# Scatter and messages one pair further back, residual and bias added in PSUM, normalisation split over two engines

### What is the reference?

```python
# 1250 nodes, 20000 edges sorted by dst, 128 features, 50 edge features, fp32
C = 0.5 * (cos(edge_weight * (PI / 10)) + 1) * (0 <= edge_weight <= 10)
h = gelu(edge_attr @ f_w0 + f_b0)
h = gelu(h @ f_w1 + f_b1)
h = gelu(h @ f_w2 + f_b2)
h = gelu(h @ f_w3 + f_b3)
msg = (x @ lin1_w)[src] * (h * C[:, None])
agg = segment_sum(msg, dst, num_segments=1250)
out = gelu(agg @ lin2_w + lin2_b) @ lin_w + lin_b
result = layernorm(x + out)
```

### Which lines change?

In the loop, the scatter of a pair is issued two pairs after it instead of one, and its messages are made one pair later, behind the bias additions of the next pair. `pre4` and `h4` get four group slots instead of two. The fourth layer's matmuls get an explicit wait on the bias addition that read the PSUM bank before. The messages still free the gather slots, and the ring still has eight groups. In the node stage the bias `lin_b` and `x` (by a matmul of `xT` with an identity) are put into the output banks before the last windows have been added, and `lin` accumulates on them; the load of `x_nodes`, `x_plus_b` and `resid` are gone. The pieces are two, four and four chunks. Statistics are read from PSUM, and the middle piece is normalised on ScalarE.

```diff
-        pre4 = sb("pre4", [TILE, 2, TILES_PER_GROUP, FEAT])
-        h4 = sb("h4", [TILE, 2, TILES_PER_GROUP, FEAT])
+        pre4 = sb("pre4", [TILE, 4, TILES_PER_GROUP, FEAT])
+        h4 = sb("h4", [TILE, 4, TILES_PER_GROUP, FEAT])
...
+        pieces = ((0, 2), (2, 6), (6, NODE_CHUNKS))
         node_bank = (ps1[0], ps1[1], ps23[0])
-        out_bank = (ps4[0], ps4[1], ps23[1])
+        out_bank = (ps23[1], ps4[0], ps4[1])
...
-                    if k == EDGE_SLOTS:
-
-                        sp.dma_start(x_sb[:, 0:FULL_CHUNKS, :],
-                                     x_nodes[0:FULL_CHUNKS * TILE, :].rearrange("(c p) f -> p c f", p=TILE))\
-                            .then_inc(late_loaded, 16)
...
+            act.dma_start(w_node_sb[:, :, :], w_node).then_inc(late_loaded, 16)
+            act.dma_start(row_lin_b_sb[:, :], row_lin_b).then_inc(late_loaded, 16)
...
+            node_gelu(0)
+            node_gelu(1)
+            node_gelu(2)
+            root(0)
+            root(1)
+            act.wait_ge(shift_done, 1)
+            c0, c1 = pieces[1]
+            for c in range(c0, c1):
+                last = nc.scalar.activation(normed[:, c, :], out_bank[1][0:TILE, (c - c0) * FEAT:(c - c0 + 1) * FEAT],
+                                            ACT.Identity, bias=shift[:, c:c + 1], scale=rstd[:, c:c + 1])
+            last.then_inc(normed_done[1], 1)
+            root(2)
+            act.wait_ge(normed_done[2], 1)
+            act.dma_start(out[FULL_CHUNKS * TILE:NODES, :], normed[0:REST, FULL_CHUNKS, :]).then_inc(out_stored, 16)
...
-                        if k > 0:
-                            scatter(g - 2)
+                        if k > 1:
+                            scatter(g - 4)
...
                         pe.wait_ge(act3_done, r * GROUPS + g + 1)
+                        pe.wait_ge(bias4_done, r * GROUPS + bias4_credit + g - 1)
...
-                scatter(GROUPS - 2)
-                scatter(GROUPS - 1)
...
+                for g in range(GROUPS - 4, GROUPS):
+                    scatter(g)
+
+            pe.wait_ge(late_loaded, 32)
+            pe.wait_ge(bias4_done, passes * GROUPS + bias4_credit)
+            for k, (c0, c1) in enumerate(pieces):
+                nc.tensor.matmul(out_bank[k][0:TILE, 0:(c1 - c0) * FEAT], ones[0:1, :],
+                                 row_lin_b_sb[:, 0:(c1 - c0) * FEAT], start=True, stop=False)
+                for c in range(c0, c1):
+                    nc.tensor.matmul(out_bank[k][0:TILE, (c - c0) * FEAT:(c - c0 + 1) * FEAT],
+                                     xT_sb[:, c * TILE:(c + 1) * TILE], ident[:, :], start=False, stop=False)
...
-                                            start=True, stop=True)
+                                            start=False, stop=(c == c1 - 1))
                 last.then_inc(node3_done, 1)
...
+                for k in range(PAIRS):
+                    add_bias4(k)
+                    if k > 0:
+                        weigh_onehot(k - 1)
+                        messages(k - 1)
+                    if k > 1:
+                        add_windows(k - 2)
+                weigh_onehot(PAIRS - 1)
+                add_windows(PAIRS - 2)
+                messages(PAIRS - 1)
+                add_windows(PAIRS - 1)
...
-                ln_chain(nc.vector.tensor_tensor(
-                    resid[:, c0:c1, :], x_plus_b[:, c0:c1, :],
-                    out_bank[k][0:TILE, 0:(c1 - c0) * FEAT].rearrange("p (c f) -> p c f", f=FEAT), ALU.add))
                 for c in range(c0, c1):
-                    last = nc.vector.bn_stats(stats[:, c, :], resid[:, c, :])
+                    last = nc.vector.bn_stats(stats[:, c, :], out_bank[k][0:TILE, (c - c0) * FEAT:(c - c0 + 1) * FEAT])
...
+            variance(0)
+            variance(1)
+            invert(0)
+            invert(1)
+            c0, c1 = pieces[1]
+            nc.vector.scalar_tensor_tensor(
+                shift[:, c0:c1].rearrange("p (c o) -> p c o", o=1), mean_var[:, c0:c1, 0:1], -1.0,
+                rstd[:, c0:c1].rearrange("p (c o) -> p c o", o=1), ALU.mult, ALU.mult).then_inc(shift_done, 1)
+            variance(2)
+            normalise(0)
+            invert(2)
+            normalise(2)
```

More of the change, by code:

```diff
@@ L51, in gathers_a_pass, with gnn_layer @@
     return gathers_before(GROUPS - GATHER_SLOTS + slot)
-def gnn_layer(nc, lin1_xT, x_nodes, srcT, edge_tables, dst_groups, edge_attrT, w_mlp, w_node, biases, row_biases, out):
+def gnn_layer(nc, lin1_xT, srcT, edge_tables, dst_groups, edge_attrT, w_mlp, w_node, biases, row_b3, row_lin_b, out):
     fp32 = mybir.dt.float32
@@ L73, in gnn_layer @@
         biases_sb = sb("biases_sb", [FEAT, 4])
-        row_biases_sb = sb("row_biases_sb", [TILE, 2, FEAT])
+        row_b3_sb = sb("row_b3_sb", [TILE, FEAT])
+        row_lin_b_sb = sb("row_lin_b_sb", [1, 4 * FEAT])
         xf_sb = sb("xf_sb", [TILE, NODE_CHUNKS, FEAT])
@@ L92, in gnn_layer @@
         span = sb("span", [GROUPS, 1])
-        ident = sb("ident", [GROUPS, GROUPS])
+        ident = sb("ident", [TILE, TILE])
         ones = sb("ones", [GROUPS, TILE])
@@ L118, in gnn_layer @@
         nodeT = sb("nodeT", [FEAT, NODES_PAD])
-        resid = sb("resid", [TILE, NODE_CHUNKS, FEAT])
-        x_plus_b = sb("x_plus_b", [TILE, NODE_CHUNKS, FEAT])
         stats = sb("stats", [TILE, NODE_CHUNKS, 6])
         mean_var = sb("mean_var", [TILE, NODE_CHUNKS, 2])
+        eps = sb("eps", [TILE, 1])
         std = sb("std", [TILE, NODE_CHUNKS])
-        eps = sb("eps", [TILE, 1])
         rstd = sb("rstd", [TILE, NODE_CHUNKS])
+        shift = sb("shift", [TILE, NODE_CHUNKS])
         normed = sb("normed", [TILE, NODE_CHUNKS, FEAT])
@@ L189, in gnn_layer @@
         std_done = sem("std_done")
-        normed_done = sem("normed_done")
+        shift_done = sem("shift_done")
+        normed_done = [sem(f"normed_done_{k}") for k in range(3)]
         l1_credit = 2 * EDGE_SLOTS
@@ L194, in gnn_layer @@
         agg_credit = 2
+        bias4_credit = 2
         block = ctx.enter_context(nc.Block())
@@ L222, in _ @@
                                      edge_attrT[k, b, :, 0:n]).then_inc(edge_loaded[k % EDGE_SLOTS], 16)
-                    if k == EDGE_SLOTS:
-                        sp.dma_start(x_sb[:, 0:FULL_CHUNKS, :],
-                                     x_nodes[0:FULL_CHUNKS * TILE, :].rearrange("(c p) f -> p c f", p=TILE))\
-                            .then_inc(late_loaded, 16)
-                        sp.dma_start(x_sb[0:REST, FULL_CHUNKS, :], x_nodes[FULL_CHUNKS * TILE:NODES, :])\
-                            .then_inc(late_loaded, 16)
-                        sp.dma_start(w_node_sb[:, :, :], w_node).then_inc(late_loaded, 16)
             out_rows = out[0:FULL_CHUNKS * TILE, :].rearrange("(c p) f -> p c f", p=TILE)
-            for k, (c0, c1) in enumerate(chunk_cuts):
-                sp.wait_ge(normed_done, k + 1)
+            for k, (c0, c1) in enumerate(pieces):
+                sp.wait_ge(normed_done[k], 1)
                 full = min(c1, FULL_CHUNKS)
                 sp.dma_start(out_rows[:, c0:full, :], normed[:, c0:full, :]).then_inc(out_stored, 16)
-            sp.dma_start(out[FULL_CHUNKS * TILE:NODES, :], normed[0:REST, FULL_CHUNKS, :]).then_inc(out_stored, 16)
-            sp.wait_ge(out_stored, 64)
+            sp.wait_ge(out_stored, 16 * (len(pieces) + 1))
         @block.gpsimd
@@ L314, in _, with node_gelu, root @@
                         rows, tiles = rows_of(g), tiles_of(g)
-                        act.wait_ge(bias4_done, r * GROUPS + g + 1)
-                        gelu(h4[0:rows, b, 0:tiles, :], pre4[0:rows, b, 0:tiles, :], None, act4_done)
-            for k, (n0, n1) in enumerate(node_cuts):
+                        act.wait_ge(bias4_done, r * GROUPS + bias4_credit + g + 1)
+                        gelu(h4[0:rows, g % 4, 0:tiles, :], pre4[0:rows, g % 4, 0:tiles, :], None, act4_done)
+            def node_gelu(k):
+                n0, n1 = pieces[k][0] * TILE, pieces[k][1] * TILE
                 act.wait_ge(node2_done, k + 1)
                 gelu(nodeT[:, n0:n1], node_bank[k][:, 0:n1 - n0], 3, node_gelu_done)
-            for k, (c0, c1) in enumerate(chunk_cuts):
+            def root(k):
+                c0, c1 = pieces[k]
                 act.wait_ge(var_done, k + 1)
@@ L341, in _ @@
             pe.wait_ge(diag_ready, 2)
-            nc.tensor.matmul(ps_agg[0][0:TILE, 0:2 * GROUPS], ones[:, :],
+            nc.tensor.matmul(ps_agg[0][0:TILE, 0:2 * GROUPS], ones[0:GROUPS, :],
                              diag[:, :, :].rearrange("p a g -> p (a g)"), start=True, stop=True).then_inc(rows_ready, 1)
@@ L394, in _, with lin2, lin @@
                         last.then_inc(l4_done, 1)
-                scatter(GROUPS - 2)
-                scatter(GROUPS - 1)
-            pe.wait_ge(late_loaded, 48)
+                for g in range(GROUPS - 4, GROUPS):
+                    scatter(g)
+            pe.wait_ge(late_loaded, 32)
```

(70 more changed lines are left out.)

7 lines of the change are left out of this document (2 added, 5 removed).

### Where does the old version spend its time?

One profiled execution on the slowest core, in us unless ns is written; L12 is line 12 of the kernel. 1 busy time (PEld: TensorE's weight loads), 2 busy tenths in 40 slices (PEclk: granted clock), 3 DMA queues, 4 the chain that ended last, 5 costly groups with the idle time before them and its releaser, 6 DMA issues.

```text
span 313.9 us, 3086 instructions
## 1 busy us (share of the span) xinstructions
PE 206.5 (66%) x916; PEld 129.2 (41%) x916; DVE 105.0 (33%) x225; ACT 108.9 (35%) x173; POOL 156.6 (50%) x165
## 2 busy tenths in 40 slices
PE   5394026319777957892787796097859597899560
PEld 4133023017444543561544463063436255567340
DVE  6500040005143241650514451141432414554345
ACT  2252001024335433440543551153434345455140
POOL 2377777703755756677274577436547475000000
PEclk9669555556979979796697999569797989999786
DMA  5572222100212212022121221112022121000002
GB/s 182 166 212 76 51 55 55 51 23 21 76 33 69 78 33 76 26 78 50 43 76 32 72 68 52 41 44 78 25 68 56 28 55 38 11 2 0 0 0 82
DMA packets 12546, 17.92 MB, mean 57 GB/s; under 512 B 3382, under 2 KB 7660, under 8 KB 12530
## 3 DMA queue, kind: packets, MB, share of 16 engines
q0 software_dynamic: 5024, 10.25, 12.5%
q1 hardware_dynamic: 7024, 7.00, 7.3%
q10 hardware_dynamic: 482, 0.48, 0.5%
HBM read 16.43 MB, written 1.28 MB: 56 GB/s over the span
## 4 chain that ended last, share of the span: by engine, by line
PE 46%; another core or an unknown queue 29%; issue 12%; DVE 7%; ACT 3%; DVEq 1%; DMA 1%
PE ps_even L382 6%; PE ps_agg_even L363 6%; PE ps_odd L391 6%; PE ps_agg_odd L363 5%; PE ps_even L391 5%; PE ps_even L355 4%; PE ps_odd L382 4%; PE ps_even L374 3%; PE ps_odd L374 3%; ACT h L285 2%; DVE message L514 2%; DMA lin_xT_sb<-in_lin_xT 1%; PE ps_even L401 1%; DVEq L479 1%
## 5 line engine op out<-in xcount | busy, mean ns | idle before, releaser
L259 POOL DMA_INDIRECT gathered<-xf_dram,src_idx x157 | 154.8, 986 | 110.1 <-issue 56.9
L285 ACT ACTIVATE h<-ps_even,biases_sb 128x512 f32<-128x512 f32 x60 | 41.0, 684 | 64.1 <-remote 24.8
L363 PE MATMUL ps_agg_even<-onehot,message 128*128 128x64 f32 x160 | 23.9, 297 | 50.2 <-issue 25.4
L285 ACT ACTIVATE h<-ps_odd,biases_sb 128x512 f32<-128x512 f32 (+1 forms) x60 | 39.8, 663 | 44.8 <-PE ps_odd L382 19.4
L283 ACT ACTIVATE h<-pre 128x512 f32<-128x512 f32 (+1 forms) x40 | 24.8, 621 | 70.7 <-DVE pre L505 59.3
L363 PEld LDWEIGHTS ps_agg_even<-onehot,message 128*128 128x128 f32 x160 | 22.1, 210 | 64.1 <-DVE message L514 33.0
L391 PE MATMUL ps_even<-w_mlp_sb,h 128*128 128x128 f32 x160 | 24.6, 300 | 15.6 <-ACT h L285 15.6
L391 PEld LDWEIGHTS ps_even<-w_mlp_sb,h 128*128 128x128 f32 x160 | 20.6, 201 | 30.9 <-ACT h L285 23.4
L391 PE MATMUL ps_odd<-w_mlp_sb,h 128*128 128x128 f32 (+1 forms) x154 | 23.4, 300 | 14.2 <-ACT h L285 14.2
L505 DVE TENSOR_TENSOR pre<-ps_even,row_biases_sb 128x512 f32<-128x512 f32 x20 | 13.8, 692 | 53.6 <-remote 17.1
L363 PEld LDWEIGHTS ps_agg_odd<-onehot,message 128*128 128x128 f32 (+1 forms) x154 | 26.0, 238 | 12.8 <-issue 12.7
(11 more groups left out here) (78 smaller groups left out, 126.5 us busy)
## 6 DMA issues: line engine op xcount, KB each, us to landing
edge_in<-in_edge_attrT SPq DMA_DIRECT2D x39, 100.0 KB
gathered<-xf_dram,src_idx POOLq DMA_INDIRECT x157
x_sb<-in_x_nodes SPq DMA_DIRECT2D x1, 576.0 KB
xf_dram<-xf_sb SPq DMA_DIRECT2D x2, 256.0 KB
out<-normed SPq DMA_DIRECT2D x2, 256.0 KB
lin_xT_sb<-in_lin_xT SPq DMA_DIRECT2D x1, 369.0 KB, 4.5
lin_xT_sb<-in_lin_xT SPq DMA_DIRECT2D x1, 320.0 KB, 3.0
w_mlp_sb<-in_w_mlp ACTq DMA_DIRECT2D x1, 256.0 KB, 4.3
```

Of the source, the lines that this page charges most:

```text
L259: nc.gpsimd.indirect_dma_start(out=gathered[0:rows_of(g), g % GATHER_SLOTS, t, :], out_offset=None, in_=xf_dram[:, :], in_offset=bass.Indi ...
L285: nc.scalar.activation(out_ap, in_ap, GELU, bias=biases_sb[:, layer:layer + 1]).then_inc(done, 1)
L363: last = nc.tensor.matmul(ps_agg[b][:, 0:WINDOW], message[0:rows, g % MESSAGE_SLOTS, t, :], onehot[0:rows, (g // 2) % 2, b * TILES_PER_GRO ...
```

### What were the times without the change?

| | before |
|---|---|
| median of three runs | 318.27 us |
| profiled execution, its own time | 315.72 us |
| span of the profile | 313.9 us |
| TensorE matmul busy | 206.5 us (66%) |
| VectorE busy | 105.0 us (33%) |
| ScalarE busy | 108.9 us (35%) |
| GpSimd busy | 156.6 us (50%) |
| mean granted TensorE clock | 0.816 |

### Did it help?

The edit cost 10.8% of the run time.

| | before | after |
|---|---|---|
| median | 319.59 us (10 runs, 315.88 to 325.09) | 355.30 us (10 runs, 349.11 to 359.17) |
| ratio to before | | 1.108, 95% interval 1.099 to 1.117 |
| profiled execution, its own time | 315.72 us | 354.56 us |
| span of the profile | 313.9 us | 352.7 us |
| VectorE busy | 105.0 us | 97.7 us |

What follows compares the result with a forecast made beforehand. It held that VectorE's unseen wait before the odd bias addition, and the gathers, keep most of the loop's lost time. Its sum was 318.3 - 8.5 + 3 - 3.5 = 309.3 us; it predicted 309 us, range 296 to 320 us.

Steps and rivals of the forecast that it cites:

- The step that two pairs lie between message and scatter after the change: In the loop, TensorE would no longer wait at the scatter: 2.1 us in an ordinary pair, 50.2 us before the even scatter.
- The term of 8.5 us for the undisturbed pairs: In the loop, some five of 20 pairs without an unseen wait gain about 1.7 us each; the others gain nothing.
- The strongest way named to a slower kernel: Gather ring as limit: slots freed about 1 us later in some 13 pairs, longer drain, 321 us; chance of slower 0.18.
- The step that the unseen wait before the odd bias addition stays: On VectorE in the loop, 45.1 us released by something unseen is untouched, so most of the loop's lost time stays.
- The term of 3 us for the deeper pipeline: After the last bias addition, two more messages, one-hot tiles, windows and eight to sixteen scatter matmuls add 3 us.
- The step that the x and bias matmuls lie in the time in which the last windows are added: In the node stage, these matmuls were to run during the last window additions; no separate time was put on them.
- The term of 3.5 us off behind the loop: VectorE's 9.6 us behind the loop shrinks by 3.5 us: residual additions go, normalisation moves to ScalarE, square-root waits overlap.

### Why was the prediction wrong?

**The main cause.** The change took 36 us more, 355.3 against 319.6 us, mainly because of the order of the blocks on VectorE. The scatter was moved one pair back, but the messages that it needs were moved back by a pair as well, behind the next pair's bias additions and one-hot tiles, and the window additions behind the messages. With this order alone put right (messages, one-hot tiles and windows ahead of the next bias additions, everything else of the change kept) the kernel took 319.5 us beside 317.0 us for the kernel before. The order costs time in two ways.

While gathers run, GpSimd and VectorE take turns: the odd bias addition starts up to 2.5 us after the last gather of a burst of eight, 1.3 to 4.6 us after its own matmuls have ended, and the next burst starts only when a message has freed a gather slot. From the odd bias addition to the next burst it was 2.07 us before and 3.40 us with the change, because the hit and one-hot tiles stand ahead of the messages. The 14 pair periods with gathers (from the third to the seventeenth odd bias addition) took 209.1 against 181.6 us, 2.0 us more each, of which these 1.3 us are the larger part. Why the bias addition also comes later after the burst in the changed kernel is not shown.

Where no gather runs, TensorE sets the pair. It runs its queue in order and stands at the scatter, which is ahead of layer 3 and now starts 3.5 us after the odd bias addition instead of 1.3 us. The last three pair periods took 34.4 against 22.5 us; with the gathers of the last 32 groups left out a pair took 8.26 us before, 10.32 us with the change, and 8.26 us with the change and the blocks in the other order.

Of the 38.8 us between the two profiled executions, 28.3 us lie in the 19 pair periods (27.5 and 11.9 us in these two parts, less 11.2 us in the first two periods), 6.0 us between the last odd bias addition and the last window, and 5.3 us in the node stage; the start was 0.8 us shorter.

**The step that two pairs lie between message and scatter after the change, so that TensorE no longer waits there.** This is the step that failed. It counted how far the consumer was moved and not how far the producer was moved with it. The distance to be counted is in positions: the last VectorE block that a scatter waits for came right behind the bias additions of the pair before, and after the change it still comes behind the bias additions of the pair before, with 2.15 us more in front of its end. The idle time before the even scatter, 50.2 us before, was forecast to go and grew to 76.3 us, with 74.3 us of it released by the window addition. That addition counts because the scatter also waits for the PSUM bank that the window of the pair before it occupies, and the change put this window behind the messages.

**The term of 8.5 us for the undisturbed pairs, and nothing for the others.** The undisturbed pairs could not gain. They took 8.2 us, and TensorE was already full in them: 10.0 of 10 us from 274 to 284 us of the kernel before, and 50.0 of 50 us when it ran with most gathers left out. The last two pair periods took 10.7 and 11.7 us with the change against 8.3 and 6.0 us. The other pairs were said to gain nothing; those with gathers lost 2.0 us each. With the order on VectorE put right the wait before the even scatter did go, to 2.5 us in all, and the 14 periods with gathers still took 179.7 us against 181.6 us. So even where that wait goes, it is worth little: the turns set these pairs.

**The strongest way named to a slower kernel: the gather ring is the limit and its slots are freed about 1 us later in some 13 pairs, 321 us.** This mechanism was real, and the sum put it at nothing. The slots came free 1.3 us later in each pair with gathers. With the messages alone moved ahead of the one-hot tiles, the next burst again started 2.07 us after the odd bias addition, and the 14 periods with gathers took 194.8 us, 14.3 us less than with the change. The kernel as a whole still took 347.3 us beside 316.9 us; the scatter then started 4.5 us after the odd bias addition, and the last three periods took 40.3 us. What the later freeing costs with nothing else changed was not run, so the 321 us cannot be judged as a price.

**The step that the unseen wait before the odd bias addition stays.** This was right as far as it went. The wait does not come from the matmuls; it goes away with the gathers: with most of them left out the even and odd additions stood 0.9 us apart. What in the gathers holds VectorE back is not settled by these runs. In the changed kernel the odd bias addition mostly came 1 to 2.5 us after the last gather of a burst, in the kernel before 0 to 1.8 us. Burst, this delay and the time to the next burst add up to the period: 9.7, 1.8 and 3.4 us make the 14.9 us of a typical pair of the changed kernel. This is why a pair with gathers mostly takes 12 to 15 us where TensorE needs 8.26 us. The Trainium skill, in SBUF — State Buffer, section Who interferes with whom, says that a VectorE instruction with two SBUF inputs contends with a GpSimd instruction that reads SBUF. The trace does not show that as the reason: in the kernel before, a one-hot comparison with two SBUF inputs ran from 154.88 us in 0.71 us while a gather was recorded from 154.87 us in 0.95 us, and the instruction that stalls is the bias addition, which reads PSUM.

**The term of 3 us for the deeper pipeline.** It was too small: from the last odd bias addition to the last window it took 10.8 us against 4.7 us, 6.0 us more, because the last pair's messages wait behind two windows and the scatters between them, with TensorE at a granted clock of 0.50 there (1.94 us for a scatter that takes 1.08 us at 1.00). With the messages and one-hot tiles ahead of the windows it was 6.3 us.

**The step that the x and bias matmuls lie in the time in which the last windows are added.** They do not: they are issued behind the last scatter, and the last window is in 0.4 us after that scatter has ended. They took until 9.5 us after the last window, ahead of the first node matmul in TensorE's in-order queue, at a granted clock of 0.50 (2.08 us for eight matmul records of 128 columns). With the node stage of the change alone and the loop as before, that gap was 8.4 us and the kernel took 322.7 us beside 316.9 us. That they would vanish if issued before the last scatters was not tried.

**The term of 3.5 us off behind the loop.** This was right: from the first node matmul on, it took 13.7 us against 17.8 us, 4.1 us less, with VectorE's part down from 9.6 to 6.4 us. It was outweighed by the 9.4 us in front of it.

**What the change was worth with the order put right.** In the profiled execution of that kernel the last odd bias addition came at 284.1 us, against 291.3 us before and 291.7 us with the node stage of the change alone. So the deeper scatter may be worth some 7 us in the loop; the longer drain (1.6 us) and the node stage (9.4 us more in front of it, 3.4 us less in it) take them back. One execution each shows this, and the runs of one kernel differ by as much, so it is not established.

### What carries over to other kernels?

When a pipeline is made deeper, list for each wait at the head of an in-order queue the last block that releases it, and where that block stands in its own engine's queue after the change; if the producer moves as far as the consumer, nothing was gained, and whatever was put in front of the producer is now on the path. List also what else the producer releases: here the messages freed the gather slots, and with that delay alone taken back the pairs with gathers took 14.3 us less. Before paying for depth, look whether the engine that is to be relieved has any idle time in undisturbed pairs: here it had none. A wait that is seen in disturbed pairs need not be worth its length either: find out which engines close the period there. Matmuls that are meant to fill idle time fill none if they are issued behind the last wait of their queue.

### What was not expected of the hardware?

The gathers on GpSimd go with a delay of VectorE instructions that do not use their data: while they ran, odd bias additions of the kernel before started up to 4.3 us after their matmuls had ended, and with 125 of the 157 gathers left out nearly all of them started within 0.04 us. With these gathers left out the kernel before fell from 316.9 to 233.1 us, and the mean granted TensorE clock rose from 0.816 to 0.889; in the undisturbed stretch it was 1.00, the level of 2.4 GHz, with TensorE busy without a gap. So the lower level is a second price of the waits: in the changed kernel the eight matmul records of a scatter took 1.94 us at 108.62 us, after 4.8 us in which TensorE stood idle, and 1.08 us in the undisturbed stretch of the same order of work, at granted clocks of 0.50 and 1.00. The Trainium skill, in TensorE: Matmul & The Clock Gate, gives an idle TensorE 1.2 GHz and a busy one 2.4 GHz; the granted clocks agree with it, and the durations differ by a factor of 1.8.
